# Six repeated flags placed behind the clearing of a sum, the turn of the rows at other tiles, and the entities loaded in two halves

### What does this kernel compute?

```python
def _L0_gnn_ref(item_embs, entity_embs, adj, W, a):
    Wh = item_embs @ W
    We = entity_embs @ W
    a1 = a[:F_out, 0]
    a2 = a[F_out:, 0]
    scores = (Wh @ a1)[:, None] + (We @ a2)[None, :]
    e = jnp.where(scores > 0, scores, ALPHA * scores)        # ALPHA = 0.2
    e = jnp.where(adj > 0, e, NEG_BIG)
    attention = jax.nn.softmax(e, axis=1)
    entity_emb_weighted = attention @ entity_embs
    h_prime = entity_emb_weighted + item_embs
    return jax.nn.elu(h_prime)

def _L1_gnn_ref(x, adj, weight, bias):
    a = (adj == 1).astype(x.dtype)
    deg = jnp.sum(a, axis=1, keepdims=True)
    x1 = a @ x / deg
    n_x = jnp.concatenate([x1, x], axis=1)
    return n_x @ weight + bias

x = _layernorm(x + _L0_gnn_ref(x, L0_gnn_entity_embs, adj, L0_gnn_W, L0_gnn_a), axis=-1)
x = _layernorm(x + _L1_gnn_ref(x, adj, L1_gnn_weight, L1_gnn_bias), axis=-1)
```

### What does the change do?

The entities are loaded in two transfers of 33 tiles, each with its own semaphore; VectorE multiplies and reduces the halves one after the other, and GpSimd waits for the second half. In the stretches that close a block, `turn_x1` stands at tile 26 instead of 24 and `weigh_x1` at 30 instead of 28; in the last stretch they stand at tiles 10 and 14. VectorE's `split_yz` moves by one pair. Of block 0's repeated flags 27 are made ahead of the clearing of layer 1's first sum and six behind the clearing of the second, ahead of `add_elu(last)`. Among the 27, `evac(U - 2)` stands behind flag 18 instead of 14 and `copy_x1T` behind flag 22 instead of 20.

```diff
@@ -24,6 +24,7 @@
 J = 125
 JT = 66
 JLAST = N - (JT - 1) * J
+EH = JT // 2
 PAIR = 2
 PW = PAIR * IB
 BP = JT // PAIR
@@ -186,7 +187,7 @@
         turn_d = turn[:, 0:2, :].rearrange("p q (r w) -> p r q w", r=4)[:, :, :, 0]
         agg_ps = [ps[:, 3 * n:3 * n + 3, 0:3 * XU] for n in range(2)]
 
-        ld_ent = sem("ld_ent")
+        ld_ent = [sem(f"ld_ent{k}") for k in range(2)]
         xs_ld = [sem(f"xs_ld{k}") for k in range(2)]
         ld_w = sem("ld_w")
         ld_1 = sem("ld_1")
@@ -312,7 +313,9 @@
             sp.dma_start(w_s[:], w_t).then_inc(ld_w, 16)
             sp.dma_start(a_s[:], a_col).then_inc(ld_w, 16)
             load_xs(0)
-            sp.dma_start(ent[:], ent_t.rearrange("p (t f) -> p t f", f=F)).then_inc(ld_ent, 16)
+            for k in range(2):
+                sp.dma_start(ent[:, k * EH:(k + 1) * EH, :], ent_t.rearrange("p (k n) -> k p n", k=2)[k]
+                             .rearrange("p (t f) -> p t f", f=F)).then_inc(ld_ent[k], 16)
             load_xs(1)
             for h in range(2):
                 sp.dma_start(wt_s[h * F:(h + 1) * F, :].rearrange("f (k o) -> f k o", k=2),
@@ -392,7 +395,7 @@
                 pool.wait_ge(var_in, b + 1)
                 pool.tensor_tensor(mom[:, 7, :], mom[:, 6, :], half[:, :], ALU.pow).then_inc(var_out, 1)
 
-            pool.wait_ge(ld_ent, 16)
+            pool.wait_ge(ld_ent[1], 16)
             load_adj(0)
             load_adj(1)
             pool.wait_ge(range_in, 2)
@@ -488,9 +491,12 @@
                 V.tensor_reduce(s_col[:, b * IT:(b + 1) * IT], x_b, AX.X, ALU.add).then_inc(s_in, 1)
 
             item_logits(0)
-            dve.wait_ge(ld_ent, 16)
-            link(V.tensor_tensor(tmp, ent[0:J], wa[0:J, 1, :].unsqueeze(1).to_broadcast([J, JT, F]), ALU.mult), prep)
-            link(V.tensor_reduce(t_lo[0:J], tmp, AX.X, ALU.add), prep)
+            for k in range(2):
+                dve.wait_ge(ld_ent[k], 16)
+                part = slice(k * EH, (k + 1) * EH)
+                link(V.tensor_tensor(tmp[:, part], ent[0:J, part], wa[0:J, 1, :].unsqueeze(1)
+                                     .to_broadcast([J, EH, F]), ALU.mult), prep)
+                link(V.tensor_reduce(t_lo[0:J, part], tmp[:, part], AX.X, ALU.add), prep)
             V.tensor_reduce(small[0:J, 0:1], t_lo[0:J], AX.X, ALU.max).then_inc(range_in, 1)
             link(V.tensor_reduce(small[0:J, 8:9], t_lo[0:J], AX.X, ALU.min), prep)
             V.tensor_scalar(small[0:J, 1:2], small[0:J, 8:9], -1.0, None, ALU.mult).then_inc(range_in, 1)
@@ -704,7 +710,7 @@
                     if closes(u) and b >= 2:
                         if k == 4:
                             copy_x1T(b - 2)
-                        if k == 7:
+                        if k == 8:
                             split_yz(b - 2)
                     if u >= 2 and k == n - 3:
                         evac(u - 2)
@@ -716,19 +722,22 @@
 
             V.memset(x16_all[:, JT - 1, :], 0.0).then_inc(x2_clear, 1)
             last = BLOCKS - 1
-            for r in range(BP):
+            def flags_again(r):
+
                 v, k = divmod(r, GROUP)
                 dve.wait_ge(score_in, (TOTAL - RING + r // 2 + 1) * PAIR)
                 dve.wait_ge(again_ld[r % ESLOTS], r // ESLOTS * 16 + 16)
                 V.tensor_scalar(edge2[v][0:J, k * PW:(k + 1) * PW], edge[0:J, r % ESLOTS, :], 1.0, None,
                                 ALU.is_equal, saturate=False).then_inc(e2_made, 1)
+            for r in range(SOON * GROUP):
+                flags_again(r)
                 if r == 8:
                     add_elu(last - 1)
                 if r == 12:
                     take_x1(last - 1)
-                if r == 14:
+                if r == 18:
                     evac(U - 2)
-                if r == 20:
+                if r == 22:
                     copy_x1T(last - 1)
                 if r == 25:
                     split_yz(last - 1)
@@ -739,6 +748,8 @@
             weigh(last)
             dve.wait_ge(acc_in, U)
             V.memset(agg_ps[1], 0.0).then_inc(agg_free, 1)
+            for r in range(SOON * GROUP, BP):
+                flags_again(r)
             add_elu(last)
             take_x1(last)
             copy_x1T(last)
@@ -905,7 +916,8 @@
                           stop=True, skip_group_check=True)
             pe.wait_ge(wa_in, 1)
             turn_items(0)
-            pe.wait_ge(ld_ent, 16)
+            for k in range(2):
+                pe.wait_ge(ld_ent[k], 16)
             EIGHT = HALF // F
             whole_eights = (JT - 1) // EIGHT
             for n in range(whole_eights):
@@ -1016,13 +1028,13 @@
                     if u + 1 < U and t == (n - TURN_PARTS[0] if early else TURN_PARTS[1]):
                         turn_parts(u + 1)
                     if closes(u) and UNITS[u][0] >= 1:
-                        if t == 24:
+                        if t == (26 if u + 1 < U else 10):
                             if u + 1 < U:
                                 pe.wait_ge(rowst_in, u + 2)
                             else:
                                 pe.wait_ge(evac_step, 2 * (U - 1))
                             turn_x1(UNITS[u][0] - 1)
-                        if t == 28:
+                        if t == (30 if u + 1 < U else 14):
                             weigh_x1(UNITS[u][0] - 1)
                     if t + 1 == n and u + 1 < U:
                         pe.wait_ge(rows_ld, rows_due(u + 1))
```

### What does the profiler show before the change?

The page is one execution under the profiler, slowest core; times in us unless marked ns, Lnnn a source line. Parts: engine busy times, 40 slices in busy tenths (PEclk is TensorE's granted clock), DMA queues, the critical chain, the costliest instruction groups (busy, mean ns, idle before and its releaser), DMA issues.

```text
span 1546.5 us, 42204 instructions
## 1 busy us (share of the span) xinstructions
PE 1342.8 (87%) x18313; PEld 722.0 (47%) x18576; DVE 1025.1 (66%) x1662; ACT 1146.9 (74%) x1112; POOL 361.7 (23%) x593
## 2 busy tenths in 40 slices
PE   6589769888989898988989898998898979998996
PEld 3233323334333333433334333333433339998996
DVE  7856887866886788678777867787682653332222
ACT  0688879989999999999999999999999960000000
POOL 1211432232232224232323322232211210000000
PEclk9799999999999999999999999999999999999998
DMA  7968999999999999999999999999986999997970
GB/s 195 184 127 154 210 184 212 163 208 162 213 157 224 178 210 165 219 179 191 192 192 193 168 220 175 213 158 222 180 174 104 201 198 280 312 318 253 305 251 22
DMA packets 135331, 304.14 MB, mean 197 GB/s; under 512 B 31953, under 2 KB 32017, under 8 KB 135017
## 3 DMA queue, kind: packets, MB, share of 16 engines
q0 software_dynamic: 79824, 219.58, 76.8%
q1 hardware_dynamic: 53017, 77.62, 15.7%
q10 hardware_dynamic: 2304, 4.20, 0.7%
HBM read 386.88 MB, written 66.91 MB: 293 GB/s over the span
## 4 chain that ended last, share of the span: by engine, by line
issue 31%; ACT 28%; PE 27%; DVE 6%; DMA 5%; POOL 1%; SPq 0%; POOLq 0%; ACTq 0%; DVEq 0%
ACT prob L802 19%; PE ps L989 18%; ACT ps L793 7%; PE ps L977 6%; DMA off<-rowst 3%; DVE best L536 2%; PE ps L1043 2%; DMA adjb<-adj_t 1%; DVE off L521 1%; ACT rowst L818 1%; DMA edge<-adj_t 1%; PE ps L964 1%; DVE ps L543 1%; DMA ent<-ent_t 1%; DVE top L578 0%
## 5 line engine op out<-in xcount | busy, mean ns | idle before, releaser
L802 ACT ACTIVATE prob<-ps,t_lo 125x1024 f32<-125x1024 f32 x528 | 580.6, 1100 | 58.3 <-PE ps L977 57.8
L989 PE MATMUL ps<-prob,ent 125*32 125x256 f32 x8448 | 577.1, 391 | 15.4 <-ACT denT L811 15.4
L793 ACT ACTIVATE ps<-s_bc,t_hi 125x1024 f32<-125x1024 f32 x503 | 562.1, 1118 | 15.9
L989 PEld LDWEIGHTS ps<-prob,ent 125*32 125x32 f32 x8448 | 223.1, 110 | 341.6 <-issue 195.3
L977 PE MATMUL ps<-off,negrow 128*128 128x512 bf16 x793 | 265.4, 390 | 125.9 <-ACT ps L793 38.7
L521 DVE TENSOR_SCALAR off<-adjb,code 125x1024 bf16<-125x1024 bf16 x528 | 234.6, 486 | 172.1 <-DMA adjb<-adj_t 108.7
L989 PE MATMUL ps<-prob,ones 125*32 125x256 f32 x4224 | 330.6, 385 | 0.0
L536 DVE TENSOR_TENSOR best<-best,off 125x2048 bf16<-125x2048 bf16 x264 | 321.7, 1219 | 1.1
L418 POOL DMA_DIRECT2D edges<-edge x214 | 122.3, 571 | 600.6 <-DVE edge L531 600.4
L1043 PE MATMUL ps<-adjb,off 125*128 125x129 f16 x4224 | 246.9, 222 | 16.8 <-DVE ps L737 8.6
L1043 PEld LDWEIGHTS ps<-adjb,off 125*128 125x128 fp8e4 x4224 | 246.2, 99 | 17.4 <-DVE ps L737 8.8
(11 more groups left out here) (122 smaller groups left out, 471.6 us busy)
## 6 DMA issues: line engine op xcount, KB each, us to landing
adjb<-adj_t POOLq DMA_DIRECT2D x264, 512.0 KB, 16.0
edges<-edge POOLq DMA_DIRECT2D x231, 256.0 KB, 14.2
off<-edges SPq DMA_DIRECT2D x77, 768.0 KB, 5.2
edge<-adj_t POOLq DMA_DIRECT2D x33, 512.0 KB, 10.7
s_bc<-s_row SPq DMA_DIRECT2D x8, 512.0 KB, 8.0
ent<-ent_t SPq DMA_DIRECT2D x1, 2112.0 KB, 8.3
x_d<-x SPq DMA_DIRECT2D x8, 260.0 KB, 19.5
xs<-x_t SPq DMA_DIRECT2D x8, 256.0 KB, 12.2
```

Source lines behind the costliest of these rows:

```text
L793: A.activation(score[g % 2][0:J], s_bc[0:J, b % 2, :], ACT.Relu, bias=t_hi[0:J, jt:jt + 1]).then_inc(relu_in, 1)
L802: A.activation(prob[0:J, g % PROBS, :], score[g % 2][0:J], ACT.Exp, bias=t_lo[0:J, jt:jt + 1]).then_inc(prob_in, 1)
L989: ins = M(ps[r * COL:(r + 1) * COL, 4 + k // 2, k % 2 * QUART:(k % 2 + 1) * QUART], side, pr[:, r * QUART:(r + 1) * QUART], start=fresh an ...
```

### How long did it take before?

| what | value |
|---|---|
| time, median of 3 | 1544.17 us |
| the profiled execution's own time | 1548.35 us |
| its span | 1546.5 us |
| TensorE (PE) busy | 1342.8 us, 87% |
| ScalarE (ACT) busy | 1146.9 us, 74% |
| VectorE (DVE) busy | 1025.1 us, 66% |
| GpSimd (POOL) busy | 361.7 us, 23% |
| mean granted clock of TensorE | 0.963 |

### What was predicted before the run?

ScalarE was taken to pace the scoring stretches, about 2.2 us a tile, and TensorE what follows. Terms: -3.9 - 10.8 + 12.3 - 1.8 + 8 = about +4, so 1549 us, range 1538 to 1560.

### What happened to the run time?

Change in run time: +1.9%.

The changed kernel takes 1574.08 us (median of 4 runs, 1571.44 to 1576.76) against 1544.13 us (median of 4) before: ratio 1.0191, 95% interval 1.0165 to 1.0216. The forecast was slower, 1549 us; the time is 14 us above its range. The profiled execution took 1571.44 us with a span of 1569.6 us.

A forecast was written before the change was run, and what follows sets the result against it.

The forecast's parts named there:

- The halves of the entities: Opening: VectorE starts its product and reduction on the first half while the second lands, about 3.9 us earlier.
- The six turns: Six closing stretches: turning the rows two tiles later avoids waiting for ScalarE's statistics copy, 1.8 us each, 10.8 us gained.
- The last stretch: Last scoring stretch: the turn at tile 10 waits for the evacuation behind flag 18; layer 1 starts 12.3 us later.
- The strongest way to the other side: Last stretch: flag loads arrive earlier, tile 10 stalls little, time about 1527 us; chance of faster overall 0.24.
- two gains: Opening and six closing stretches: 3.9 us from entities in halves and 10.8 us from later turns.
- start without idle: Start of layer 1: the first 240 matmuls run without idle, saving 1.8 us.
- The six flags: Layer 1: six flags behind the clearing, 1.23 us each, push the last block's x1 by 7.4 us or more; 8 us stall.

### Why the forecast had the direction and missed the size

**Main cause.** Three placements cost time. First, in the last scoring stretch the turn of the rows at tile 10 makes TensorE wait 19.87 us for an evacuation that stands behind repeated flag 18, and the flags are paced by their loads; with the turn back at tile 24 and the weighing at 28 the kernel took 1553.01 us instead of 1574.08, so 21.1 us. Second, six flags between the clearing and the last block's normalisation make TensorE wait 10.53 us for x1; with them ahead of the clearing it took 1561.40 us, so 12.7 us. Third, the split one pair later in the closing stretches delays x1's store, which the next weighing waits for, as it writes the same buffer; the kernel before with the turn and weighing two tiles later and this split took 1551.98 us, and 1539.25 us with the split left in place, so 12.7 us. By the ratios to the executions of the kernel before in each comparison the three are 23, 14 and 12.5 us. The first two overlap: with the turn at tile 24 the six flags cost nothing that stands out (1551.98 us with all flags in front, the entities in one load and the evacuation behind flag 14; 1553.01 us with six behind, the entities in halves and the evacuation behind flag 18). By the traces, the early clearing then lets layer 1 start 4.7 us sooner and the wait for x1 takes that back; with the turn at tile 10 the scoring ends too late for the early clearing to be of use, and only the wait is left.

**The halves of the entities: forecast 3.9 us earlier, wrong.** The sum counted VectorE's product and reduction and left out what follows them, GpSimd's reduction over the partitions. VectorE was done 2.5 us earlier, but that reduction started at 22.03 instead of 22.30, 9.8 us behind GpSimd's load issues in both traces. The statistics' copy that opens the scoring came at 42.43 instead of 42.45, and the first exponential at 52.12 instead of 52.30.
**The six turns: forecast 10.8 us gained, wrong, and this is the step that failed most.** The forecast took it that the turn of the rows two tiles later in six closing stretches gains 1.8 us each, and gave the split, moved along with it, no price. Measured, turn, weighing and split together cost 6.4 us. The wait for the statistics' copy did vanish: 11.1 us in six waits before, none after. That a gain is there was shown only with the split left behind pair 7: 1539.25 us, ratio 0.9972, so 4 us by the ratio and 5.4 by the medians, half of the forecast. The split is a few short VectorE instructions, but it is also the last producer of x1's store, which took 22.21 us to land, and the weighing one stretch later waits for it. In the trace of before that wait was already 6.5 us in six times, so there was no slack. With the later split, 2.8 to 4.6 us later behind the end of its closing stretch, it was 21.0 us, the sweep behind it came later, TensorE waited 11.4 us for the maxima, and the kernel lost what the closing stretches had gained and more. With the split in place the store cost 2.7 us and the maxima 0.5, but other waits had grown: VectorE's for the adjacency from 93.7 to 137.8 us, and TensorE's for the tiles whose relu VectorE writes from 15.9 to 28.2 us. These are where the other half of the 10.8 us may have gone; no run separates them.

A rival was that the loads of the adjacency lose the gain. They do not do so alone: with a quarter of the partitions not loaded and the software queue at 86.5% instead of 98.5%, the new places with the later split still gave 1542.67 against 1541.59 us with the old ones, and the wait for the store was 18.3 against 0.8 us. But the loads set much of what that wait costs: the places cost 6.4 us with full loads and 1.1 us with the lighter ones, where TensorE's wait for the maxima was 2.9 us. How the 12.7 us of the split share out between the store and the loads is not shown. x1's store took 22.0 us amid the full loads (median of four), 20.9 us amid the lighter ones, and 6.55 us in layer 1 without them. The Trainium skill, "DMA: Bandwidth & Descriptors", section "Issuing engines are not separate DMA queues", says that transfers issued from different engines run on the same 16 DMA engines and interleave. By that, the trace agrees: the store is issued from the SyncE queue, the loads from GpSimd's, and it takes 3.4 times as long beside them.

**The last stretch: forecast 12.3 us later, right.** The wait was put at about 19.5 us, from 1216 to 1235.5, and measured 19.87 us; layer 1 was to start 12.3 us later and did so by 12.14. What made this step hold is that the pace of the flags was taken from the trace of the kernel before, 2.46 us each by the loads of `edge`, and not from VectorE's 1.23 us. The strongest way to the other side, that flag loads come early enough for tile 10, did not happen: flag 18 came at 1234.26 against 1233.76. (Its 1527 us do not follow from the terms either; the two gains alone lead from 1544.17 to 1529.5.) The place of the evacuation has a share in the wait: in the kernel before it stood behind flag 14 and ran at 1224.37, in the changed kernel at 1235.41. With it behind flag 14, tile 10 would have waited some 9 us, an estimate from these times; no run tried it. The start without idle gave 13.80 us for the first 240 matmuls instead of 15.50, near the forecast 1.8 us.

**The six flags: forecast 8 us of stall, right in kind, too small.** Undoing them gave 12.7 us. The sum had 7.4 us for the flags and hardly anything for the last flag's load, which is issued only after the first of the six; it made VectorE wait 3.84 us more. And the wait itself slows what follows: in the changed kernel the granted clock was 1.00 over the first matmuls of layer 1, and 0.63 in the 5.1 us behind the 10.53 us of idle, so most of these at the lower level of 1.2 GHz, where 48 matmuls took 4.21 us instead of 2.89.

**The sum.** Forecast: halves -3.9, turns -10.8, last stretch +12.3, start without idle -1.8, six flags +8, about +4, which gives 1548 us and not the 1549 written down. Measured, by medians: turn, weighing and split at the new places +6.4; the six flags, the halves and the later evacuation, with the last turn at tile 24, +1.0; tile 10 on top of that +21.1; together +28.5 of the 29.95. The other 1.5 us are the distance between the medians of before in the two comparisons (1544.13 and 1545.62). Of the 26 us missed, about 17 are the turns and the split and up to 3.9 the halves: the gains that did not come explain more than the costs that grew. The direction was right because the wait at tile 10 and the six flags were seen; the rest of the sum pointed the other way.

### What carries over to other kernels?

Before a small instruction is moved, follow what it produces to the last reader, transfers included: a split some 3 to 5 us later in six stretches cost twelve, because a 22 us store with no slack stood behind it. When an engine's work is moved ahead in its program, look up when the thing that it waits for really comes, by the pace of the transfers that feed it, not by the length of its instructions. When a phase is made shorter ahead of a wait, check the next wait on every engine that takes part: here it was GpSimd's first reduction and the row maxima.

### What did the runs show that I had not expected?

- Between its second load issue and its first reduction over partitions GpSimd did nothing visible for 9.74 and 9.79 us, though in the changed kernel the reduction's input was ready at about 18.2 us, 3.8 us before it ran.
- A quarter less to load from the sixth pair on took only 3 us off the kernel (1541.59 us), though the software queue went from 98.5% to 86.5% busy: its fullness was worth little to the pace of the scoring. The loads still took 14.0 us to land instead of 16.2, and VectorE still waited 76.5 us for them instead of 93.7.
- TensorE's idle time has a price beyond its length. After the 19.87 us wait at tile 10 the granted clock was 0.53 over the next 5 us, and 16 gathering matmuls took 1.94 us instead of 1.07.
